# Second attention: results copied out of the banks, squares on GpSimd, values of four pairs at once and projections in float32r parts

**Profiler page.** How to read it: one execution, slowest core, us unless ns; L and a number is a source line. 1 busy time by engine, 2 the same in 40 slices (tenths; PEclk the granted TensorE clock), 3 DMA queues, 4 the chain that set the end, 5 groups by cost and what they waited for, 6 DMA issues and landing times.

```text
span 920.1 us, 16207 instructions
## 1 busy us (share of the span) xinstructions
PE 879.8 (96%) x6172; PEld 402.0 (44%) x6172; DVE 643.0 (70%) x1129; ACT 589.5 (64%) x1019; POOL 85.8 (9%) x141
## 2 busy tenths in 40 slices
PE   5799999999999999899999999999999999999997
PEld 2122222232222222588888853333334633333496
DVE  6999999999999993475575566655555555555543
ACT  4078988888999999532243356766676266766722
POOL 1000000000000003023232301001100010000000
PEclk8579999999999999999999999999999999999999
DMA  2301011001100002011112824313500134000001
GB/s 57 41 2 28 15 19 25 2 2 25 20 3 21 18 2 96 1 35 35 53 35 58 120 36 70 55 14 55 78 5 1 36 54 50 1 1 1 1 1 46
DMA packets 33435, 28.05 MB, mean 30 GB/s; under 512 B 3856, under 2 KB 32976, under 8 KB 33360
## 3 DMA queue, kind: packets, MB, share of 16 engines
q1 hardware_dynamic: 29400, 23.42, 14.2%
q10 hardware_dynamic: 3960, 3.61, 2.5%
HBM read 9.52 MB, written 1.05 MB: 11 GB/s over the span
## 4 chain that ended last, share of the span: by engine, by line
PE 52%; ACT 2%; DVE 2%; issue 1%; DMA 1%; ACTq 0%; DVEq 0%
PE bank L1317 15%; PE pair L1045 9%; PE pair L1299 8%; PE bank L1057 6%; PE bank L1269 4%; PE bank L1326 4%; PE bank L1365 3%; PE bank L204 2%; PE bank L1597 1%; PE pair L1583 1%; ACT probs L1395 1%; DMA first_arena<-parts 1%; ACT work L1410 0%; DVE work L1646 0%; PE bank L310 0%
## 5 line engine op out<-in xcount | busy, mean ns | idle before, releaser
L816 DVE TENSOR_REDUCE tops<-pair 128x1 f32<-128x1024 f32 x256 | 295.7, 1219 | 8.9 <-PE pair L508 6.9
L701 ACT ACTIVATE probs<-bank 128x512 f32<-128x512 f32 x512 | 275.5, 595 | 30.8 <-PE bank L531 26.3
L1395 ACT ACTIVATE probs<-pair 128x1024 f32<-128x1024 f32 x192 | 151.1, 812 | 73.5 <-PE pair L1299 73.2
L540 PE MATMUL bank<-probs,v_op 128*32 128x256 f32 x2048 | 164.3, 393 | 5.1 <-ACT work L714 4.6
L1317 PE MATMUL bank<-probs,v_sb 128*64 128x512 f32 (+3 forms) x768 | 165.5, 511 | 0.0
L508 PE MATMUL pair<-k_op,first_arena 56*128 56x512 bf16 x480 | 149.0, 391 | 4.6 <-DVE tops L816 4.0
L531 PE MATMUL bank<-first_arena,k_op 59*128 59x512 bf16 x480 | 149.0, 382 | 1.7 <-DVE work L788 0.9
L1089 ACT ACTIVATE work<-pair 128x512 f32<-128x512 f32 x64 | 37.9, 599 | 99.0 <-PE pair L1045 92.3
L1483 DVE TENSOR_SCALAR probs<-probs 128x1024 f32<-128x1024 f32 (+3 forms) x160 | 84.7, 529 | 23.8 <-ACT probs L1395 23.0
L1045 PE MATMUL pair<-x_parts,w_parts 128*128 128x512 f32 x384 | 98.5, 405 | 1.1 <-DVE work L1124 1.1
L1478 DVE SCALAR_TENSOR_TENSOR probs<-probs,tri 128x256 f32<-128x256 f32 x128 | 54.7, 428 | 62.7 <-ACT probs L1395 61.0
(11 more groups left out here) (142 smaller groups left out, 765.5 us busy)
## 6 DMA issues: line engine op xcount, KB each, us to landing
second_arena<-parts SPq DMA_DIRECT2D x48, 128.0 KB, 4.3
first_arena<-parts SPq DMA_DIRECT2D x49, 64.0 KB
first_arena<-parts ACTq DMA_DIRECT2D x24, 128.0 KB, 4.8
first_arena<-parts SPq DMA_DIRECT2D x24, 128.0 KB, 4.4
w_up<-gate_w SPq DMA_DIRECT2D x16, 128.0 KB, 2.5
w_up<-up_w SPq DMA_DIRECT2D x16, 128.0 KB, 2.6
w_down<-down_w SPq DMA_DIRECT2D x16, 128.0 KB, 2.6
x<-x_in SPq DMA_DIRECT2D x4, 256.0 KB, 3.4
```

Source lines behind the costliest of these rows:

```text
L540: mm = nc.tensor.matmul(banks[2][32 * h:32 * h + 32, cols], v_op[:, tile, :], probs[:, 2 * (kt % 2) + h // 2, h % 2, cols], start=(kt == 0 ...
L701: nc.scalar.activation(probs[:, 2 * (kt % 2) + h // 2, h % 2, :], bank[:, :], ACT.Exp, scale=SCALE0 / COPIES0).then_inc(s_exp, 1)
L816: nc.vector.tensor_reduce(tops[:, u, t, h:h + 1], pair_banks[turn % 2][:, :, :], axis=AX.XY, op=ALU.max).then_inc(s_red, 1)
L1395: nc.scalar.activation(probs[:, i % 4, :, q0:CH], pair_banks[i % 2][:, :, q0:CH], ACT.Square, bias=1.0, scale=0.25).then_inc(s_square, 1)
```

**Old kernel.**

| | before |
|---|---|
| median of 3 runs, us | 922.85 (922.54 to 925.12) |
| profiled execution: its own time, us | 922.1 |
| profiled execution: span of the trace, us | 920.1 |
| PE busy | 879.8 us, 96% |
| DVE busy | 643.0 us, 70% |
| ACT busy | 589.5 us, 64% |
| POOL busy | 85.8 us, 9% |

**Reference program.**

```python
# x: (2, 1024, 128), layer-normalised before each part, each part added to x
q = (x @ Wq.T).reshape(b, l, 16, 16).transpose(0, 2, 1, 3)
k = (x @ Wk.T).reshape(b, l, 16, 16).transpose(0, 2, 1, 3)
v = (x @ Wv.T).reshape(b, l, 16, 64).transpose(0, 2, 1, 3)
qf, kf = taylor_exp(q), taylor_exp(k)      # [1, x / 2, (x (x) x) / (4 sqrt 2)], so qf.kf = 1 + s/4 + (s/4)^2/2
A_qk = jnp.tril(jnp.einsum('bhnd,bhmd->bhnm', qf, kf))
y = jnp.einsum('bhnm,bhme->bhne', A_qk, v)
y = y * rsqrt(mean(y * y, axis=-1, keepdims=True) + 1e-5) * g_weight
out = y.transpose(0, 2, 1, 3).reshape(b, l, 1024) @ Wo.T
```

**Patch.** Values: a class `Values` computes, for one key tile and four pairs of heads, 512 columns at once, from two-part float32r operands in three matmuls, into eight tiles that stay for four pairs; the first four such tiles are made in the last steps of the experts. The `build` projections use the same parts in three float32r matmuls instead of one in float32; GpSimd makes the parts of the weights during the experts. The items of a pair are reordered so that wide and narrow ones alternate. A finished chunk is copied out of its bank by ScalarE into SBUF (`results`), which frees the bank; GpSimd squares it and splits the square into two float32r parts, and the mean is two float32r matmuls, four or five items after the copy instead of one or two after the squaring. Of the last two results, the mean now stands behind the early gate and up matmuls of the feed-forward.

```diff
     def tensor_project(self, pe, m, bank):
         bt, half, c, which = self.place(m)
         first = SEQ * bt + CH * c
-        self.nc.tensor.matmul(bank[:, :], self.weights[:, which, half, :], self.xnT[:, first:first + CH],
-                              start=True, stop=True).then_inc(self.s_proj, 1)
+        for n, (wp, xp) in enumerate(((0, 0), (0, 1), (1, 0))):
+            mm = self.nc.tensor.matmul(bank[:, :], self.weights[:, wp, which, half, :], self.tokens[:, xp, first:first + CH],
+                                       start=(n == 0), stop=(n == 2))
+        mm.then_inc(self.s_proj, 1)
...
+class Values:
+    TILE_ORDER = (0, 3, 1, 2, 7, 6, 5, 4)
+    def __init__(self, nc, sem, tokens, weights, tiles):
+        self.nc, self.tokens, self.weights, self.tiles = nc, tokens, weights, tiles
+        self.s_v, self.s_vcopy = sem("s_a_v"), sem("s_a_vcopy")
+    def place(self, n):
+        group, i = divmod(n, KT)
+        return group // 2, group % 2, self.TILE_ORDER[i]
+    def ready(self, group, kt):
+        return KT * group + self.TILE_ORDER.index(kt) + 1
...
+    def tensor(self, pe, n, bank):
+        bt, half, kt = self.place(n)
+        token, column = SEQ * bt + P * kt, CH * half
+        for i, (xp, wp) in enumerate(((0, 0), (0, 1), (1, 0))):
+            mm = self.nc.tensor.matmul(bank[:, :], self.tokens[:, xp, token:token + P], self.weights[:, wp, column:column + CH],
+                                       start=(i == 0), stop=(i == 2))
+        mm.then_inc(self.s_v, 1)
+    def vector_copy(self, dve, n, bank):
+        dve.wait_ge(self.s_v, n + 1)
+        self.nc.vector.tensor_copy(self.tiles[self.place(n)[2]], bank[:, :]).then_inc(self.s_vcopy, 1)
...
+        values = Values(nc, sem, tokens, wv_parts, [xnT[:, CH * n:CH * (n + 1)] for n in range(4)]
+                        + [work[:, CH * n:CH * (n + 1)] for n in range(3, 6)] + [late_value[:, :]])
...
+    VALUE = {STEPS - 4 + n: n for n in range(4)}
...
+    def weight_parts(pool, n):
+        raw = wv_raw[:, CH * n:CH * (n + 1)] if n < 2 else wqk_raw[:, :, :, :].rearrange("p a b n -> p (a b n)")
+        high, low = ((wv_parts[:, m, CH * n:CH * (n + 1)] for m in range(2)) if n < 2 else
+                     (wqk_parts[:, m, :, :, :].rearrange("p a b n -> p (a b n)") for m in range(2)))
+        nc.gpsimd.tensor_scalar(high, raw, 1.0, None, ALU.mult).then_inc(s_wparts_high, 1)
+        pool.wait_ge(s_wparts_high, n + 1)
+        nc.gpsimd.tensor_tensor(low, raw, high.bitcast(F32), ALU.subtract).then_inc(s_wparts, 1)
...
+            if k in VALUE:
+                n = VALUE[k]
+                pe.wait_ge(operands.s_rest, 3 + min(n, 1))
+                if n >= 2:
+                    pe.wait_ge(values.s_vcopy, n - 1)
+                values.tensor(pe, n, banks[2 + n % 2])
...
-                next_norm.scalar_copy(act, k - TURN - 1, [banks[2], banks[3]])
+                next_norm.scalar_high(act, k - TURN - 1, banks[2 + k - TURN - 1], tokens)
...
-    y_square, log_mean, rstd = (work[:, CH * n:CH * (n + 1)] for n in range(3))
...
+    results = [work[:, CH * n:CH * (n + 1)] for n in range(2)]
+    rstd = work[:, CH * 2:CH * 3]
+    y_square = spare[:, :, :, :].rearrange("p a b n -> p (a b n)")
+    y_parts = sb("y_parts", [P, 2, CH], F32R)
...
-    ITEMS = [(c, kt) for c in range(2) for kt in range(TPC * (c + 1))]
+    ITEMS = [(0, 0), (0, 3), (0, 1), (0, 2), (1, 0), (1, 7), (1, 3), (1, 6), (1, 1), (1, 5), (1, 2), (1, 4)]
...
-    EARLY_TASK = {0: ("build", 4), 1: ("build", 6), 2: ("build", 7), 4: ("build", 8), 5: ("build", 10), 8: ("build", 12),
-                  9: ("build", 13), 10: ("build", 15)}
-    LATE_TASK = {0: ("build", 5), 1: ("turn", 2), 2: ("turn", 3), 4: ("build", 9), 5: ("build", 11), 9: ("build", 14)}
-    RSTD_PAIR, NORMALISE = 0, {0: 2, 1: 3}
+    TASKS = {(0, 4): ("values", 4), (0, 6): ("values", 5), (0, 8): ("values", 6), (0, 10): ("values", 7),
...
+             (1, 1): ("build", 4), (1, 7): ("build", 5), (2, 1): ("build", 6), (2, 7): ("build", 7),
+             (3, 0): ("turn", 2), (3, 4): ("turn", 3), (3, 8): ("values", 8), (3, 10): ("values", 9),
...
+             (8, 4): ("values", 20), (8, 6): ("values", 21), (8, 8): ("values", 22), (8, 10): ("project", 2),
...
+        def result_parts(q):
+            pool.wait_ge(s_result, q + 1)
+            y = results[q % 2]
+            if q:
+                pool.wait_ge(s_ylo, q)
+            nc.gpsimd.tensor_tensor(y_square, y, y, ALU.mult).then_inc(s_ysq, 1)
+            pool.wait_ge(s_ysq, q + 1)
+            if q:
+                pool.wait_ge(s_mean, q)
+            nc.gpsimd.tensor_scalar(y_parts[:, 0, :], y_square, 1.0, None, ALU.mult).then_inc(s_yhi, 1)
+            pool.wait_ge(s_yhi, q + 1)
+            nc.gpsimd.tensor_tensor(y_parts[:, 1, :], y_square, y_parts[:, 0, :].bitcast(F32), ALU.subtract).then_inc(s_ylo, 1)
...
-        def values(g, r):
-            bt = g // PAIRS
-            if g or r:
-                pe.wait_ge(s_vcopy, 2 * g + r)
-            if r == 0 and g - 1 in LATE_TASK:
-                consumed(LATE_TASK[g - 1])
-            elif r == 0 and g - 1 in EARLY_TASK:
-                consumed(EARLY_TASK[g - 1])
-            pair = (g - PAIRS * bt) * P
-            for k in range(4):
-                col = SEQ * bt + P * (4 * r + k)
-                mm = nc.tensor.matmul(banks[2][:, P * k:P * (k + 1)], xnT[:, col:col + P],
-                                      wv_sb[:, pair:pair + P], start=True, stop=True)
-            mm.then_inc(s_v, 1)
...
-            if kt == 0 and g:
-                pe.wait_ge(s_y, 2 * g + c - 1)
-            elif kt == 0:
-                pe.wait_ge(s_acc, TPC * (EXPERTS * CHUNKS - 1 + c))
-            if c == 0 and kt == 0:
-                pe.wait_ge(s_vcopy, 2 * g + 1)
-            if kt == TPC:
-                pe.wait_ge(s_vcopy, 2 * g + 2)
+            if i in (0, LAST[0]):
+                if g:
+                    pe.wait_ge(s_result, 2 * g + c - 1)
+                else:
+                    pe.wait_ge(s_acc, TPC * (EXPERTS * CHUNKS - 1 + c))
+            if g % GROUP_PAIRS == 0:
+                pe.wait_ge(values.s_vcopy, values.ready(g // GROUP_PAIRS, kt))
+            column = P * (g % GROUP_PAIRS)
             for h in range(2):
-                mm = nc.tensor.matmul(banks[c][DV1 * h:DV1 * (h + 1), q0:CH], v_sb[:, kt, DV1 * h:DV1 * (h + 1)],
-                                      probs[:, i % 4, h, q0:CH], start=(kt == 0), stop=(i + 1 == LAST[c]))
+                mm = nc.tensor.matmul(banks[c][DV1 * h:DV1 * (h + 1), q0:CH],
+                                      values.tiles[kt][:, column + DV1 * h:column + DV1 * (h + 1)],
+                                      probs[:, i % 4, h, q0:CH], start=(i in (0, LAST[0])), stop=(i + 1 == LAST[c]))
...
         def mean(q):
-            pe.wait_ge(s_ysq, q + 1)
+            pe.wait_ge(s_ylo, q + 1)
             if q:
                 pe.wait_ge(s_log, q)
-            nc.tensor.matmul(banks[3][:, :], means[:], y_square, start=True, stop=True).then_inc(s_mean, 1)
+            for n in range(2):
+                mm = nc.tensor.matmul(banks[3][:, :], means[:], y_parts[:, n, :], start=(n == 0), stop=(n == 1))
+            mm.then_inc(s_mean, 1)
...
-                if i == 3 and g:
+                if i == 7 and g:
                     mean(2 * g - 1)
-                if i == 4 and g in EARLY_TASK:
-                    pe.wait_ge(s_vcopy, 2 * g + 2)
-                    perform(EARLY_TASK[g])
-                if i == 7 and g == PAIRS:
-                    pe.wait_ge(s_y, 2 * PAIRS)
-                    project(0, 1, range(PAIRS), lambda t: banks[3][:, P * t:P * (t + 1)])
-                    consumed(EARLY_TASK[g])
-                    project(0, 0, range(PAIRS), lambda t: banks[2][:, P * t:P * (t + 1)])
-                    pe.wait_ge(s_added, 1)
-                if i == 8:
+                if (g, i) in TASKS:
+                    place = PLACES.index((g, i))
+                    if place:
+                        consumed(TASKS[PLACES[place - 1]])
+                    perform(TASKS[g, i])
+                if i == N - 1:
+                    if g == PAIRS:
+                        pe.wait_ge(s_added, 1)
                     mean(2 * g)
...
             next_norm.tensor(pe, c, norm_banks)
+        dense_early[0](pe)
         mean(4 * PAIRS - 1)
-        dense_early[0](pe)
...
-        def result_square(g, c):
+        def result(g, c):
             q = 2 * g + c
             act.wait_ge(s_sum, N * g + LAST[c])
-            if q:
-                act.wait_ge(s_mean, q)
-            nc.scalar.activation(y_square, banks[c][:, :], ACT.Square, scale=0.5).then_inc(s_ysq, 1)
+            if q >= 2:
+                act.wait_ge(s_ylo, q - 1)
+                act.wait_ge(s_y, q - 1)
+            nc.scalar.activation(results[q % 2], banks[c][:, :], ACT.Copy, scale=0.5).then_inc(s_result, 1)
         def result_rstd(q):
             act.wait_ge(s_mean, q + 1)
             if q:
```

(140 more changed lines are left out.)

180 lines of the change are left out of this document (76 added, 104 removed).

**Forecast.** TensorE was taken to bound the second attention: 36.9 us less by busy time, 28 us by starts, 2 to 4 us of waits saved and taken back, net 29 us; 894 us predicted, 80% within 883 to 908 us.

**Effect.** The kernel now needs 0.6% less time.

| | before | after |
|---|---|---|
| median, us (8 runs each) | 922.84 | 918.58 (914.73 to 919.14) |
| span of the profiled execution, us | 920.1 | 917.2 |
| experts' first matmul to first scores of the second attention, us | 378.7 to 539.8 | 379.8 to 548.1 |
| first scores to the transposes behind the last sums, us | 327.8 | 313.0 |
| those transposes to the end, us | 52.5 | 56.1 |

The ratio is 0.994, with a 95% interval of 0.9928 to 0.9953: 4.3 us faster, where 29 were forecast. "The stage" is the second attention from its first scores to the transposes behind its last sums. The three stretches, taken from the timelines, give -14.8 us in the stage itself, +8.3 us ahead of it and +3.6 us behind it; together -2.9 us, the difference of the spans. Of the 8.3 us, 1.1 had come before the experts' first matmul, where the change touches nothing.

The account below looks back on a forecast made before the run.

Parts of the forecast that it names:

- GpSimd's three operations on a result hide: Second attention: three 512-column GpSimd operations per chunk, some 4 us, hide in five items of about 1.4 us, 2 us to spare.
- one such stretched add: A masked add of VectorE took 0.57 us while GpSimd ran, where it mostly takes 0.43.
- the way in which the time might come out on the other side: VectorE and GpSimd slow each other, TensorE waits over 1 us at 32 means and many sums: about 927 us; slower, 0.06.
- changes little: Experts: values and parts that move into them change little.
- the values: Second attention: values fall from 36.9 us to 24.6 us as 32 groups of three float32r matmuls, 12.3 us less.
- 28 for 36.9 us: TensorE's gain from values, means and projections: 36.9 us by busy time, taken as 28 us by start-to-start times.
- a mean at 0.51 us: Second attention: a mean goes from 1.12 us busy to two matmuls of 0.51 us; 32 means give 19.5 us.
- A projection: A projection goes from 1.09 us to 0.77 us busy; 16 give 5.1 us.
- TensorE did set the pace: Second attention: TensorE's slices are full, DVE and ACT busy about 55 to 65%, so TensorE time counts unless a wait opens.
- freed banks and order: Second attention: earlier freed banks and alternating widths may save 2 to 4 us of waits.
- ScalarE did not take it back: Second attention: fuller ACT, the same work in a shorter time, takes back as much as the 2 to 4 us of waits saved.

**Why the prediction was wrong.**

The forecast was 894 us (883 to 908) and the kernel takes 918.6. The direction was right, the size was not: of 29 us of gain, 4.3 came.

**Main cause: the squares on GpSimd stretch VectorE's masks and adds, which the forecast had weighed and let pass.** It said that GpSimd's three operations on a result hide, because the mean comes five items later. They do: with all of GpSimd's work kept and the means no longer waiting for it, the kernel took 917.7 us. But the same VectorE operations on the same shapes took 618 instead of 428 ns (the masked add of 256 columns) and 996 instead of 694 ns (the add of 1024 columns), and TensorE's sums wait for them. With GpSimd's operations cut to 8 columns they were back at 464 and 690 ns, VectorE was busy 189.7 instead of 245.7 us of the stage, TensorE idle 3.2 instead of 10.8 us, and the kernel took 907.8 us. That is 10.8 us of the missing 24.7; 9.5 us of them stand in the stage itself. The forecast had seen one such stretched add, 0.57 for 0.43 us, and used it only as the way in which the time might come out on the other side. That step failed: it reasoned on when the squares are ready, and not on what GpSimd does to VectorE meanwhile. The Trainium skill, SBUF — State Buffer, section "Who interferes with whom", says that a GpSimd instruction contends for a shared port pair with a VectorE instruction in a two-port mode, and, if it reads SBUF, with one that has two SBUF inputs; the pair is locked for a whole instruction, and the second to begin is blocked. The traces agree: three VectorE operations that began inside a GpSimd operation ended 0.28 us (a masked add), 0.54 us (a 1024-column add) and 0.15 us (a router operation) after it, each about 0.15 us less than it takes undisturbed (0.43, 0.69 and 0.29 us).

**Second cause: three gaps of TensorE outside the stage.** The forecast said of the work moved into the experts that it changes little, and of the hand-overs behind the experts and behind the stage it said nothing. Together the gaps cost 9.7 us: with the three mended and the stage untouched the kernel took 908.9 us.
- In the experts, GpSimd now splits weights while VectorE works on the router. One router operation of 0.29 us took 1.24 us, ending 0.15 us after the GpSimd operation it had met; TensorE's gap grew from 1.42 to 2.39 us. Moving the weight parts does not mend this for certain: it brought the gap to 1.43 us in one run and left it at 2.48 us in another, where VectorE came to the router later and met the experts' own weight split.
- The first projection waited for the low parts of both chunks of tokens, although it reads the first one alone: 1.82 us, where there had been no gap.
- In the tail, the transposes' parts stood behind the second-last result's logarithm, exponential and scaling: 3.33 us of idle TensorE instead of 0.81. The mean that used to fill this time had been moved behind the next matmuls. With the order alone mended 1.66 us are left.

Behind each gap the granted clock was 0.66 to 0.73 for 5 us, where it had been 1.00, so that each cost about 1.7 us more than its length. The stretch from the experts' first matmul to the stage shows it: 161.1 us before the change, 168.3 after it, 164.4 in a run that kept both gaps there (2.03 and 1.82 us) but not the lower clock, and 161.7 with the gaps mended. What moved into the experts, without the gaps, thus costs 0.6 us on balance, and there "changes little" was right. The Trainium skill, TensorE: Matmul & The Clock Gate, section "What's actually happening", says that an idle spell puts the array at 1.2 GHz until it has been busy again. The traces agree on the two levels, but not on every gap: the same two gaps of the experts and the first projection lowered the clock in the kernel after and not in that other run. Why it fell in one and not in the other is open.

**Mis-sized term: the values.** The forecast took 12.3 us off for them, from a busy time of 1.15 us for a group of four float32 matmuls against 0.77 us for three float32r ones. From start to start the old group took 0.96 to 1.00 us, 0.99 in the middle, and the new one 0.81, so 32 groups save 5.8 us. The forecast did allow for overlapping busy times in its total (28 for 36.9 us), but with a start-to-start time of the means alone. It took a mean at 0.51 us and it is 0.57, from 0.96: 12.1 us for 31 of them, instead of 14 by starts. A projection went from 0.96 to 0.80 us. Of the 24.7 us that are missing, these terms are what is left with both causes taken away: the kernel then took 900.6 us, 6.6 us above the forecast. The two causes and these terms were not told apart more finely than that: the two gains taken singly, 10.8 and 9.7 us, exceed the joint one by 2.5 us.

**What was right.** TensorE did set the pace: without GpSimd's work in the way the stage fell from 327.8 to 303.5 us, 24.3 us. The matmuls just named give 23 us of this (12.1 for means, 1.9 for twelve projections, 5.8 for values, and 3.2 because four value groups are now made in the experts). What is left, 1 to 2 us, are waits that went: TensorE's idle time in the stage fell from 5.4 to 3.2 us, where the forecast gave 2 to 4 us to freed banks and order. The order alone gives some 2 us, if anything: with the old order the kernel took 920.2 us. ScalarE did not take it back, as the forecast had let it; it was busy 213.4 us of the stage before and after.

So the sum by stretches, from the traces: 24.3 us gained in the stage, 9.5 given back there to GpSimd's interference, 8.3 ahead of the stage and 3.6 behind it, leaves the 2.9 us that the two profiled spans differ by (9.5 is the stage at 313.0 us against 303.5). The putting of the squares on GpSimd was still no loss as a whole: with the squares back on ScalarE and the mean in float32 the kernel took 930.0 us.

**What to carry to other kernels.**

Work moved to GpSimd is not free because GpSimd is idle: look whether VectorE, at the same time, runs operations that another engine waits for, and compare the mean duration of unchanged VectorE groups, since the wait stands inside them. When a wait is widened (two chunks instead of one) or an operation that filled a hand-over is moved, price the hole that it leaves at TensorE; a hole of 2 to 3 us here cost its length and, in about every second case or more, some 1.7 us of clock. For matmul groups take start-to-start times from the timeline on both sides, never a busy sum on one side.

**What the runs showed of the hardware.**

- A short TensorE gap could cost the clock, but not always. Over the kernel after and the runs made from it, six of eleven gaps of 1.81 to 2.53 us (at the router and the first projection) were followed by a lower clock, and all five of 2.99 to 3.48 us behind the stage. Behind 1.42 us, before the change, it stayed at 1.00.
- The length of one gap does not settle it. At the first scores of the stage stands a gap of 1.00 us; in the run with the gaps mended and in the one with the squares on ScalarE the clock was 0.50 some 2 to 4 us later, in the kernel after it stayed at 1.00.
- VectorE's stretch goes with the columns of GpSimd's operations: with 8 columns (0.24 to 0.26 us each) the 1024-column add took 690 ns, with 512 columns (1.17 to 1.61 us) 996 ns. It goes as well with which operations meet: the 768-column add took 551 ns in the new order of items and 857 ns in the old one.
- Whether an operation is stretched hangs on how it overlaps. In the stage after the change, 1024-column adds outside every GpSimd operation took 0.66 to 0.69 us; of 29 that began inside one, 28 ended 0.54 to 0.65 us after it.
- VectorE operations that read a bank were not stretched: twelve of 512 columns (copies of the values and subtractions) began inside a GpSimd operation and took 0.66 to 0.69 us, as the others of their kind did.
- GpSimd's copy of 512 float32 columns into float32r took 1.61 us in the stage and 1.49 us in the experts.
